# All h tiles ahead of the transposes of g, the s2 row turned right behind g

### What does this kernel compute?

```python
def _L0_gnn_ref(x, W, a, beta, mask):
    h = jnp.einsum('bnc,cf->bnf', x, W)
    a1, a2 = (a[:F_, 0], a[F_:, 0])
    s1 = jnp.einsum('bnf,f->bn', h, a1)
    s2 = jnp.einsum('bnf,f->bn', h, a2)
    e = jax.nn.leaky_relu(s1[:, :, None] + s2[:, None, :], negative_slope=ALPHA)
    e = e * mask[None, :, :]
    att = jax.nn.softmax(e, axis=2)
    h_prime = jnp.einsum('bij,bjf->bif', att, h)
    return jax.nn.elu(h_prime + beta * h)
...
def _L1_gnn_ref(neuron_states, adjacency, Wq, Wk, Wv):
    q = jnp.einsum('bnd,ed->bne', neuron_states, Wq)
    k = jnp.einsum('bnd,ed->bne', neuron_states, Wk)
    v = jnp.einsum('bnd,ed->bne', neuron_states, Wv)
    rel = jnp.einsum('bnd,bmd->bnm', q, k)
    rel = adjacency.T[None, :, :] * rel
    rel = rel / jnp.linalg.norm(rel, axis=2, keepdims=True)
    return jnp.einsum('bnm,bmd->bnd', rel, v)
h = jnp.maximum(_layernorm(x, axis=-1), 0.0)
x = x + _L0_gnn_ref(h, L0_gnn_W, L0_gnn_a, L0_gnn_beta, adj)
h = jnp.maximum(_layernorm(x, axis=-1), 0.0)
x = x + _L1_gnn_ref(h, adj, L1_gnn_Wq, L1_gnn_Wk, L1_gnn_Wv)
```

### What does the change do?

All four h tiles of `nxt` now stand ahead of the transposes of g. The transposes of s2 follow right behind those of g, ahead of the product t, and write the first bank of ps_D (the output's) in place of the first bank of ps_B. They wait for the s copies and for the first half of the output of `last`, no longer for h_lo. The two score tiles z alternate between the two banks of ps_B, which held h, so the first score waits for the second half of h_lo. ScalarE and VectorE are put in the matching order: both halves of h, then gT, then the first two scores or maxima, then tT. The product rel's last block waits for the last z in place of the last e, and the transposes of h0 wait for the last e in place of the last z.

```diff
@@ -130,8 +130,8 @@
         ps_A, ps_B, ps_C, ps_D = (ctx.enter_context(nc.psum_tensor(f"ps_{n}", [P, 2, N], F32)) for n in "ABCD")
         attT_ps = [ps_A[:, t % 2, :] for t in range(NT)]
         h_ps = [ps_A, ps_B]
-        s2_ps = ps_B[:, 0, :]
-        z_ps = [ps_B[:, 1, :], ps_D[:, 0, :]]
+        s2_ps = ps_D[:, 0, :]
+        z_ps = [ps_B[:, 0, :], ps_B[:, 1, :]]
         norm_ps = ps_C[:, 0, :].rearrange("p (t m) -> p t m", t=NT)
 
         final_out_ps = [ps_B[:, 0, 0:C], ps_B[:, 1, 0:C], ps_C[:, 0, 0:C], ps_C[:, 1, 0:C]]
@@ -351,9 +351,8 @@
 
                 if t == 0:
                     act.wait_ge(s2_done, b.now)
-                if t == 1:
-
-                    wait(act, out_added[0], b.before - 1)
+
+                    act.wait_ge(h_lo_done[1], b.now)
                 if t > 1:
                     act.wait_ge(e_done[t - 2], b.now)
                 act.activation(z_ps[t % 2], s2_ps, ACT.Prelu, bias=s_sb[:, t, 0:1],
@@ -433,18 +432,16 @@
                     normalise1(1, cur)
                 if nxt:
                     upper_h(0, nxt)
+                    upper_h(1, nxt)
                 if cur:
                     upper_gT(0, cur)
                     upper_gT(1, cur)
                 if nxt:
-                    upper_h(1, nxt)
+                    scores(0, nxt)
+                    scores(1, nxt)
                 if cur:
                     upper_tT(0, cur)
                     upper_tT(1, cur)
-                if nxt:
-                    scores(0, nxt)
-                    scores(1, nxt)
-                if cur:
                     upper_v(0, cur)
                 if nxt:
                     exponent(0, nxt)
@@ -629,20 +626,20 @@
                 if nxt:
                     copy_s(0, nxt)
                     lower_h(0, nxt)
+                    copy_s(1, nxt)
+                    lower_h(1, nxt)
                 if cur:
                     lower_gT(0, cur)
                     lower_gT(1, cur)
-                if nxt:
-                    copy_s(1, nxt)
-                    lower_h(1, nxt)
-                if cur:
-                    lower_tT(0, cur)
-                    lower_tT(1, cur)
                 if nxt:
                     if nxt.index == 0:
                         dve.wait_ge(adj_in, DMA)
                     masked_max(0, nxt)
                     masked_max(1, nxt)
+                if cur:
+                    lower_tT(0, cur)
+                    lower_tT(1, cur)
+                if nxt:
                     invert_sum(0, nxt)
                 if cur:
                     lower_v(0, cur)
@@ -754,8 +751,8 @@
                 tr.then_inc(att_turned[t], 1)
 
             def turn_h0(b):
-                wait(pe, z_done[NT - 1], b.before)
                 wait(pe, e_done[2], b.before)
+                wait(pe, e_done[3], b.before)
                 pe.wait_ge(h0_done, b.now)
                 for c in range(CT):
                     for t in range(NT):
@@ -845,8 +842,12 @@
                     mm.then_inc(t_done[c], 1)
 
             def turn_s2(b):
+
+                wait(pe, out_added[0], b.before - 1)
+                if b.index == 0:
+                    pe.wait_ge(W_ext_done, 1)
                 for p in range(2):
-                    pe.wait_ge(h_lo_done[p], b.now)
+                    pe.wait_ge(s_copied[p], b.now)
                 for t in range(NT):
                     tr = pe.transpose(s2_ps[:, cols(t)], s_sb[:, t, 1:2].to_broadcast([P, P]), ident[:])
                 tr.then_inc(s2_done, 1)
@@ -868,7 +869,7 @@
                         wait(pe, out_added[1], b.before)
                     if r == 3:
                         if nxt:
-                            pe.wait_ge(e_done[3], nxt.now)
+                            pe.wait_ge(z_done[3], nxt.now)
                         else:
                             wait(pe, out_added[0], b.before)
                     product(rel_ps[r], [both(gT_hi, gT_lo, k, cols(r)) for k in range(CT)],
@@ -901,19 +902,16 @@
                     if nxt.index == 0:
                         make_WvT()
                         pe.wait_ge(W_ext_done, 1)
-                    h_tile(0, nxt)
-                    h_tile(1, nxt)
+                    for t in range(NT):
+                        h_tile(t, nxt)
                 if cur:
                     turn_g(cur)
-                if nxt:
-                    h_tile(2, nxt)
-                    h_tile(3, nxt)
-                if cur:
-                    t_product(cur, nxt)
                 if nxt:
                     turn_s2(nxt)
                     if nxt.index == 0:
                         make_G()
+                if cur:
+                    t_product(cur, nxt)
                 if cur:
                     v_product(cur)
                     rel_product(cur, nxt)
```

### What does the profiler show before the change?

The page is one execution under the profiler, slowest core; times in us unless marked ns, Lnnn a source line. Parts: engine busy times, 40 slices in busy tenths (PEclk is TensorE's granted clock), DMA queues, the critical chain, the costliest instruction groups (busy, mean ns, idle before and its releaser), DMA issues.

```text
span 521.4 us, 10263 instructions
## 1 busy us (share of the span) xinstructions
PE 499.2 (96%) x3547; PEld 464.5 (89%) x3547; DVE 391.1 (75%) x989; ACT 355.5 (68%) x707; POOL 312.5 (60%) x469
## 2 busy tenths in 40 slices
PE   4687999999999999999999999999999999999996
PEld 4587998989989898998989899998989999898985
DVE  4575787877778877777888777878877776867655
ACT  3556858677785866778586767858676785947642
POOL 2232774839477483938658393865839384573924
PEclk9987999999999999999999999999999999999999
DMA  8101011020201002020200202020020101001011
GB/s 287 36 1 40 2 47 36 3 80 2 82 1 51 32 2 82 1 82 1 60 23 2 82 2 82 0 73 12 1 81 2 41 2 40 2 1 41 2 41 41
DMA packets 18590, 19.54 MB, mean 37 GB/s; under 512 B 614, under 2 KB 18026, under 8 KB 18538
## 3 DMA queue, kind: packets, MB, share of 16 engines
q1 hardware_dynamic: 18538, 18.88, 11.4%
HBM read 10.49 MB, written 8.39 MB: 36 GB/s over the span
## 4 chain that ended last, share of the span: by engine, by line
PE 90%; ACT 3%; DVE 3%; POOL 1%; issue 1%; DMA 1%; DVEq 0%; ACTq 0%; POOLq 0%
PE ps_C L739 9%; PE ps_C L735 9%; PE ps_C L740 8%; PE ps_D L740 8%; PE ps_D L739 8%; PE ps_D L735 8%; PE ps_A L753 5%; PE ps_A L735 4%; PE ps_A L739 4%; PE ps_A L740 4%; PE ps_B L762 3%; PE ps_A L838 3%; PE ps_A L839 3%; PE ps_A L844 3%; PE ps_C L828 3%; PE ps_B L740 2%
## 5 line engine op out<-in xcount | busy, mean ns | idle before, releaser
L265 POOL TENSOR_SCALAR att<-att,row_inv 128x512 f32<-128x512 f32 x64 | 44.7, 698 | 134.9 <-DVE row_inv L530 134.9
L273 POOL TENSOR_TENSOR rel_lo<-rel,rel_hi 128x512 fp32r<-128x512 f32 x64 | 81.4, 1302 | 7.7 <-ACT rel_hi L393 7.6
L739 PE MATMUL ps_C<-h_lo,attT_hi 128*128 128x256 f32 x256 | 66.6, 293 | 0.1
L740 PE MATMUL ps_C<-h_hi,attT_lo 128*128 128x256 f32 x256 | 63.9, 280 | 0.0
L337 ACT ACTIVATE g<-x1p,bias,rstd 128x256 f32<-128x256 f32 x64 | 34.8, 591 | 40.7 <-POOL bias L253 40.7
L740 PE MATMUL ps_D<-v_hi,rel_lo 128*128 128x256 f32 x240 | 60.2, 283 | 0.0
L739 PE MATMUL ps_D<-v_lo,rel_hi 128*128 128x256 f32 x240 | 60.1, 283 | 0.0
L365 ACT ACTIVATE att<-e,minus_max 128x512 f32<-128x512 f32 x64 | 46.4, 725 | 16.6 <-DVE minus_max L524 16.6
L534 DVE TENSOR_TENSOR attT_lo<-ps_A,attT_hi 128x512 fp32r<-128x512 f32 x64 | 42.6, 686 | 15.6 <-ACT attT_hi L370 15.6
L739 PEld LDWEIGHTS ps_C<-h_lo,attT_hi 128*128 128x128 f32 x256 | 48.1, 188 | 2.5 <-DVE attT_lo L534 0.3
L740 PEld LDWEIGHTS ps_C<-h_hi,attT_lo 128*128 128x128 f32 x256 | 48.3, 189 | 0.0
(11 more groups left out here) (138 smaller groups left out, 1547.7 us busy)
## 6 DMA issues: line engine op xcount, KB each, us to landing
x_sb<-in_x SPq DMA_DIRECT2D x16, 512.0 KB, 4.7
out<-y_out SPq DMA_DIRECT2D x15, 512.0 KB, 3.2
adj_sb<-in_adj SPq DMA_DIRECT2D x1, 1024.0 KB, 8.2
out<-y_out SPq DMA_DIRECT2D x2, 256.0 KB, 2.2
w_stage<-in_L_gnn_W SPq DMA_DIRECT2D x1, 256.0 KB
w_stage<-in_L_gnn_Wv SPq DMA_DIRECT2D x1, 256.0 KB, 5.6
w_stage<-in_L_gnn_Wq SPq DMA_DIRECT2D x1, 256.0 KB, 5.1
w_stage<-in_L_gnn_Wk SPq DMA_DIRECT2D x1, 256.0 KB, 5.9
```

The costliest lines, as they stand in the source:

```text
L265: pool.tensor_scalar(att[:, t, :], att[:, t, :], row_inv[:, t:t + 1], 1.0, ALU.mult, ALU.mult).then_inc(scaled[t], 1)
L273: pool.tensor_tensor(rel_lo[:, t, :], rel[:, t, :], rel_hi[:, t, :].bitcast(F32), ALU.subtract).then_inc(rel_lo_done[t], 1)
L739: pe.matmul(dst, lhs[k][0], rhs[k][1], start=False, stop=False)
L740: mm = pe.matmul(dst, lhs[k][1], rhs[k][0], start=False, stop=k == n - 1)
```

### What were the times without the change?

| | |
|---|---|
| time, median of 3 runs | 522.04 us (521.8 to 524.07) |
| profiled execution, its own time | 523.2 us |
| its span | 521.4 us |
| TensorE (PE) busy | 499.2 us, 96% |
| VectorE (DVE) busy | 391.1 us, 75% |
| ScalarE (ACT) busy | 355.5 us, 68% |
| GpSimd (POOL) busy | 312.5 us, 60% |
| chain that ended last | PE 90%, ACT 3%, DVE 3% |

### What happened to the run time?

Change in run time: +1.1%.

The changed kernel took 527.25 us (median of 526.13 to 530.47), the kernel before 521.92 us beside it: a ratio of 1.0108 (95% interval 1.0066 to 1.0149), so 5.3 us slower.

The account below looks back on a forecast made before the run. TensorE was taken to bound the kernel, with no work removed. From 522.0 us, 5.2 for waits over 15 rounds was added and 2.0 for the edges taken off: 525.2 us, between 521.5 and 528.5.

Parts of the forecast that it names:

- t would wait some 0.45 us a round for gT_hi: Middle round, before product t: TensorE comes to t at 259.1 us, gT_hi's first half is ready at 259.55.
- The reason given for that wait: ScalarE's order: gT_hi is copied behind the second half of h_hi, which waits for VectorE's second s copy, ending near 258.42.
- the start of the copy: ScalarE, middle round: h_hi's second half starts at 258.45 us, gT_hi 0.49 later; its first half takes about 0.6.
- The price of a round: TensorE's wait before t, some 0.45 us, less 0.09 from product v: about 0.35 net in each of 15 rounds, 5.2 us.
- The 0.09 that the product v was to give back: Each round: product v no longer stands behind transposes, which saves an estimated 0.09 us.
- The edges, the first round and the first scores: Start of the kernel: moved h tiles in the first round and earlier first scores together save 2 us.
- the gain of some tenths: First scores start some tenths of a us earlier, since s2 is turned beside h_lo rather than behind it.
- the moved h tiles were to fill TensorE's wait for g: First round: TensorE's 1.9 us wait for g takes in the two moved h tiles, about 1.5 us.

### Why was the prediction right in its sum, and wrong in its reason?

**The main cause.** The change moves the h tiles out of the gap between the transposes of g and the product t. The product needs gT_hi, the high part of the transposed g, which ScalarE copies out of PSUM. With nothing in the gap TensorE's weight loads stand idle for 0.88 us during this hand-over, and TensorE, which was busy without a gap, now has only 0.36 us of s2 transposes to do meanwhile. It stands still for about half a microsecond in every round: from the second graph's t to the fifteenth's, 13 rounds, the changed kernel takes 400.7 us instead of 393.6, which is 0.55 us a round. With the new banks alone the kernel took 520.82 us; with only TensorE's order changed from there, it took 522.43 us with one h tile left in the gap and 532.18 us with nothing in it. The change took 527.25, the kernel before 521.92.

**The forecast of slower, 525.2 us, was right**; it measured 527.25. The step that t would wait some 0.45 us a round for gT_hi held in the main: t started 0.55 us after TensorE was free.

**The reason given for that wait was wrong.** The prediction held that gT_hi would be late because ScalarE copies it behind the second half of h_hi. With the gT copies put ahead of that half, the kernel took 526.93 us (523.81 in its fastest run), not the 521 that this reason asks for, and the wait before t in a middle round only fell from 0.52 to 0.44 us. Over the 13 rounds that order was worth 1.5 us of the 7.1. With nothing ahead of it, gT_hi starts 0.97 us after the first transpose of g (258.52 to 259.49); behind h_hi, in the changed kernel, 1.04 us after it (257.36 to 258.40): two conditions that come true less than a tenth of a microsecond apart. The prediction followed one of them and never asked when the other would have allowed it. It still found the start of the copy: 258.94 us forecast, 258.40 measured in a round whose first h_hi also starts 0.54 earlier (256.49 for 257.03). That was luck, since the two conditions nearly coincide. The chain of waits in the page errs in the same way: it turns off to VectorE (16%) and ScalarE (10%), since h_hi came last by a hair; with the gT copies put first it stays on TensorE for 89% again, and the kernel is hardly faster.

**The price of a round was too low**: 0.35 us forecast, 0.55 measured. The prediction let t start in the instant in which the copy ends. The copy of gT's first half, from 258.40 and some 0.595 us long, ended near 259.00; the weight load came at 259.11 and the matmul at 259.14, 0.14 us later, and the first matmul then took 0.31 us to the next where 0.23 is usual. That is about 0.2 us for starting again after a wait, which the sum left out. The 0.09 that the product v was to give back, since it no longer stands behind transposes, came: its first pair of matmuls takes 0.23 us in place of 0.32. So a round costs 0.55 + 0.08 - 0.09 = 0.54 us.

**The edges, the first round and the first scores, were put too low as well**: 2.0 us forecast in the kernel's favour. 15 rounds of 0.55 are 8.2 us, and the time grew by 5.3, which leaves 2.9. So the two misses, 3.0 us in the price and 0.9 in the edges, partly cancel in the sum. Of the 2.9 the banks alone, with the old order, gave 0.9 us (0.2 to 1.5); with the s2 row in its new bank the first s2 transposes no longer wait for h_lo and start at 19.23 us in place of 21.49, so the gain of some tenths was mis-sized there. The rest was put down to the first round, where the moved h tiles were to fill TensorE's wait for g. The long wait stayed, 1.8 us after 1.9, and a shorter one of 0.8 went away; beside the banks alone, with 3.0 us of such waits, it is 1.2 less. That this makes up the rest was not tried by itself, and some 0.8 us stays unaccounted for.

**The kernel before had shown the price already.** In its last round there is no next graph and so no h tile between the transposes of g and t, and its list of waits has one wait of t for gT_hi, of 0.6 us in the matmul row; the weight loads stand idle there for 0.8 us. That is near the 0.88 us of the run with nothing in the gap. Less the 0.36 us of s2 transposes it leaves about 0.45, an estimate without any chain through ScalarE.

The Trainium skill, "Perfetto Trace Analysis", section "Matmuls" (under "Optimizing Tensor Performance"), advises to let independent matmul groups rotate through PSUM banks, so that the evacuation of one (its copy out of PSUM) runs beside the matmuls of the next. The runs agree: the h tiles were that next group for the evacuation of gT, and one of them was nearly enough (522.43 us), while a gap with none cost 10 us more than before.

### What carries over to other kernels?

Where an engine that sets the time hands a result to another engine and needs it back, the work that it does meanwhile is cover, and an order is judged by that cover: here a copy needed about 0.9 us from the transposes to the next matmul, and 0.36 us of work left half a microsecond open in each round. When a late start follows from two conditions, work out both times before naming a cause; where they lie within a tenth of each other, taking one away changes little, here 0.08 of 0.52 us in a middle round. A first or last round that lacks one stage can be a free experiment in the trace before. To price a round, compare stretches of equal granted clock: here the two kernels had 0.85 and 1.00 between 28 and 58 us, and 1.00 in both from the second graph's t on.

### What was not expected of the hardware?

A wait costs more than its visible idle time: the matmul row of the changed kernel shows 0.30 us of idle before t, the weight loads 0.52, and the first matmul behind it takes 0.31 us instead of 0.23.
